# Unread table products on TensorE in the waits of the norms, the channel mixes and the experts' routing

## What was changed

A helper `unread` issues n products of 320 columns of the table `cstb` (bf16) into a PSUM bank; no instruction reads what they write. It is called in four kinds of place on TensorE's program: twelve products ahead of the first wait of each of the eight norms, twelve after the last product of each channel mix, and 18, 56 and 28 at three waits of the experts' routing. Nothing else is changed.

```diff
+        def unread(bank, n):
+
+            for _ in range(n):
+                nc.tensor.matmul(ps[:, bank, 0:320], left, cstb[:, 0:320], start=True, stop=True)
+
         class Norm:
...
             def tensor(self, pe, groups=None):
+                if groups is None or groups[0] == 0:
+                    unread(self.banks[1], 12)
                 for g in groups or range(self.n // 4):
                     pe.wait_ge(self.normed, g + 1)
...
                     value(NC - 1)
+                    unread(0, 12)
...
                     ins.then_inc(logits, 1)
 
+                    unread(0, 18)
                     pe.wait_ge(chosen, 1)
...
+                    unread(0, 56)
                     pe.wait_ge(who_ready, 1)
...
                     ins.then_inc(holders_found, 1)
+                    unread(0, 28)
                     pe.wait_ge(moe_loaded, 48)
                     pe.wait_ge(expert_known, 1)
                     pe.wait_ge(rows_known, 1)
```

## What the kernel has to compute

```python
x = x + _L0_attn_a_ref(_layernorm(x, axis=-1), ...)    # causal softmax attention, 16 heads
x = x + _L0_ffn_ref(_layernorm(x, axis=-1), ...)       # channel mix
x = x + _L0_attn_b_ref(_layernorm(x, axis=-1), ...)    # gated linear attention
x = x + _L0_ffn_ref(_layernorm(x, axis=-1), ...)       # channel mix
x = x + _L1_attn_a_ref(_layernorm(x, axis=-1), ...)    # retention
x = x + _L1_ffn_ref(_layernorm(x, axis=-1), ...)       # 8 experts, each token takes 2
x = x + _L1_attn_b_ref(_layernorm(x, axis=-1), ...)    # lightning attention
x = x + _L1_ffn_ref(_layernorm(x, axis=-1), ...)       # 8 experts, each token takes 2
...
xr = mu_r * x + (1.0 - mu_r) * x_prev                  # channel mix
xk = mu_k * x + (1.0 - mu_k) * x_prev
r = jax.nn.sigmoid(jnp.einsum('btc,dc->btd', xr, W_r))
k = jnp.einsum('btc,dc->btd', xk, W_k)
k_act = jnp.square(jax.nn.relu(k))
out = r * jnp.einsum('btc,dc->btd', k_act, W_v)
...
logits = x @ gate_w                                    # experts
mult, sel = _sparse_mixer_routing(logits)              # the two largest logits and their weights
w = jnp.sum(mult[:, :, None] * (sel[:, :, None] == jnp.arange(E)[None, None, :]), axis=1)
h = jax.nn.silu(jnp.einsum('th,ehf->etf', x, w1)) * jnp.einsum('th,ehf->etf', x, w3)
out = jnp.einsum('etf,efh,te->th', h, w2, w)
```

## The kernel as it stood

| before | |
|---|---|
| time, median of 3 runs | 1183.82 us (1183.71 to 1185.48) |
| time of the profiled execution | 1184.85 us |
| its span | 1183.1 us |
| mean granted clock of TensorE | 0.906 |
| TensorE products, busy | 964.7 us (82%) |
| TensorE weight loads, busy | 495.9 us (42%) |
| VectorE, busy | 808.8 us (68%) |
| ScalarE, busy | 510.1 us (43%) |
| GpSimd, busy | 431.0 us (36%) |

### One profiled run, no edit

One profiled execution on the slowest core, in us unless ns is written; L12 is line 12 of the kernel. 1 busy time (PEld: TensorE's weight loads), 2 busy tenths in 40 slices (PEclk: granted clock), 3 DMA queues, 4 the chain that ended last, 5 costly groups with the idle time before them and its releaser, 6 DMA issues. The chain is left out here.

```text
span 1183.1 us, 17682 instructions
## 1 busy us (share of the span) xinstructions
PE 964.7 (82%) x6003; PEld 495.9 (42%) x6003; DVE 808.8 (68%) x1504; ACT 510.1 (43%) x1048; POOL 431.0 (36%) x506
## 2 busy tenths in 40 slices
PE   5497899999999999769867964599983994399993
PEld 3232322322222332346644423366651664156662
DVE  6886989999888770388987976533347786733335
ACT  5344577687877677432012111133334431123333
POOL 3320110011011111236853871266642785146661
PEclk9598999999999899979978996699996997689997
DMA  5843500000000000332101201011112210111114
GB/s 126 176 93 55 108 2 1 1 2 2 1 2 1 2 3 1 137 94 70 40 0 32 68 9 36 15 44 42 43 35 80 63 37 1 38 32 43 43 43 121
DMA packets 50205, 51.47 MB, mean 44 GB/s; under 512 B 7668, under 2 KB 39804, under 8 KB 50108
## 3 DMA queue, kind: packets, MB, share of 16 engines
q1 hardware_dynamic: 45128, 40.11, 13.5%
q0 software_dynamic: 4992, 10.23, 3.2%
HBM read 33.22 MB, written 16.91 MB: 42 GB/s over the span
## 5 line engine op out<-in xcount | busy, mean ns | idle before, releaser
L724 DVE TENSOR_REDUCE mpart<-ps 128x2 f32<-128x1024 f32 (+3 forms) x320 | 324.8, 1061 | 47.6 <-PE ps L775 29.2
L852 ACT ACTIVATE arena<-ps 128x512 f32<-128x512 f32 (+3 forms) x640 | 291.7, 543 | 132.1 <-PE ps L792 131.6
L792 PE MATMUL ps<-arena 51*128 51x512 bf16 (+3 forms) x640 | 175.2, 357 | 13.2 <-DMA arena<-mrow 6.3
L806 PE MATMUL ps<-arena,w 128*32 128x512 f32 (+3 forms) x1280 | 153.4, 551 | 2.8 <-ACT arena L852 2.1
L775 PE MATMUL ps<-arena 51*128 51x512 bf16 (+3 forms) x640 | 141.5, 361 | 12.1 <-DVE mpart L724 5.8
L694 POOL TENSOR_SCALAR_AFFINE_SELECT arena<-arena 128x512 f32<-128x512 f32 x64 | 40.6, 635 | 299.3 <-ACT arena L852 219.9
L1689 ACT ACTIVATE arena<-ps 128x512 f32<-128x512 f32 x78 | 46.6, 597 | 219.4 <-PE ps L1752 161.0
L1096 POOL TENSOR_TENSOR arena<-arena 128x512 f32<-128x512 f32 x96 | 121.0, 1272 | 46.2 <-DVE arena L1148 45.8
L1599 DVE COPY arena<-ps 128x128 f32<-128x128 f32 x78 | 22.8, 292 | 150.6 <-PE ps L1742 137.5
L792 PEld LDWEIGHTS ps<-arena 51*128 51x128 bf16 x640 | 49.3, 94 | 167.5 <-ACT arena L852 130.4
L1148 DVE TENSOR_TENSOR_SCAN arena<-ps,arena 128x512 f32<-128x512 f32 x96 | 118.3, 1253 | 0.4 <-POOL arena L1101 0.4
(11 more groups left out here) (265 smaller groups left out, 1440.5 us busy)
## 6 DMA issues: line engine op xcount, KB each, us to landing
w<-in_w SPq DMA_DIRECT2D x2, 2048.0 KB, 11.0
arena<-results SPq DMA_DIRECT2D x16, 256.0 KB, 5.1
arena<-q_stack SPq DMA_DIRECT2D x8, 384.0 KB
arena<-k_stack SPq DMA_DIRECT2D x8, 384.0 KB
arena<-g_v SPq DMA_DIRECT2D x9, 256.0 KB, 4.5
arena<-r_v SPq DMA_DIRECT2D x9, 256.0 KB, 3.6
arena<-l_v SPq DMA_DIRECT2D x9, 256.0 KB, 3.6
tokens<-arena SPq DMA_DIRECT2D x8, 256.0 KB, 2.4
```

Of the source, the lines that this page charges most:

```text
L724: nc.vector.tensor_reduce(out=mpart[:, 2 * pl:2 * pl + 2, t, kc], in_=ps[:, bank:bank + 2, 0:width], axis=AX.X, op=ALU.max).then_inc(ring_ ...
L792: nc.tensor.matmul(ps[:, n % ST, off:CH], rows(Ks, j % 2, 2 * g + j // 2, kt * P, (kt + 1) * P), rows(Qs, j % 2, 2 * g + j // 2, c * CH + ...
L806: ins = nc.tensor.matmul(ps[32 * j:32 * j + 32, O, off:CH], vg[kt // (NT // 2)][:, kt % (NT // 2), g * GH + j, :], probs[:, u % 2, j, off: ...
L852: nc.scalar.activation(probs[:, n % 2, j[0], off:CH], ps[:, (GH * n + j[0]) % ST, off:CH], ACT.Exp, scale=float(HD) ** -0.5).then_inc(exp_ ...
```

## Expected

TensorE, slowed by its clock, was taken to bound the experts' stages and pace each stage's opening. Experts 7, mixes 2, linear attentions 1 each and lightning's output norm 0.5 sum to about 12.5 us: 1171.5 us, range 1165 to 1179.

## Timing with the edit

The edit hardly moved the run time (-0.42%).

| | before | after |
|---|---|---|
| time, median of 6 runs | 1183.54 us (1181.50 to 1185.48) | 1178.10 us (1177.38 to 1179.71) |
| ratio to before | | 0.9958 (95% interval 0.9944 to 0.9971) |
| span of the profiled execution | 1183.1 us | 1177.9 us |
| its mean granted clock | 0.906 | 0.933 |
| TensorE products, busy | 964.7 us x6003 | 1009.3 us x6327 |

The account below looks back on a forecast made before the run.

Parts of the forecast that it names:

- the two experts' stages: Both experts' stages, routing and first tile: filling TensorE's waits keeps its clock high and saves 7 us for both.
- The first tile's two leading products: First tile of an experts' stage: L1751 and L1752 run at the high clock and give back about 2 us.
- the faster logits: Experts' routing: the logits save 0.5 us per experts' stage.
- The last piece of the products that find the holders of the seats: Experts' routing, last piece of L1729: saves 0.3 us per experts' stage.
- The 28 products behind that piece: Routing, third wait, of 5.02 us: 28 products take about 4 us at the high clock and fit inside it.
- the channel mixes: Both channel mixes: each can save about 2 us; half counted as the clock may fall in transpose gaps, 2 us together.
- the price of the 18 and the 56 products: Routing's first two waits, 4.27 and 9.79 us: the products take about 2.5 and 8 us at the high clock.
- the bound on an overrun: Routing: 56 products overrun at the low clock, but it ends about 4 us after work resumes; overrun near 1 us.
- its way to a slower kernel: Low-clock products delay eight norms by 0.5 us, two routings overrun 2 to 4 us: about 1191 us; slower, chance 0.07.
- the linear attentions and lightning's output: Openings of three linear attentions save 1 us each; lightning's output norm saves 0.5 us.

Follow-up runs that it names:

- the second profile: The full change measured once more, unchanged, against the kernel before on another chip: 1172.76 us, ratio 0.9923 to 1182.26 us.

## Review

### Why the direction was right and the size wrong

**Main cause of the gain: shown.** The kernel became 5.0 us faster because unread products raise TensorE's granted clock ahead of work that other engines wait for. In the first experts' stage the clock in the wait for VectorE's places went from 0.50 to 1.00 (the two levels are 1.2 and 2.4 GHz), and the first tile's first product from 2.07 to 1.12 us. With the same 324 products cut from 320 to 32 columns the clock stayed at 0.50, the first tile's product at 2.07 us, and the time at 1.0000 of before (0.9988 to 1.0011). So busy time did it, not the added instructions. The Trainium skill (TensorE: Matmul & The Clock Gate, Part 1) puts it so: the slow clock is the default state and activity lifts it. These runs agree.

**Mis-sized: the two experts' stages, forecast 7 us, measured 3.15 in the first profile of the change (364.42 - 361.27) and 4.96 in the second.** This is the largest miss of the sum. The first tile's two leading products gave back nearly what was put on them (2 us forecast; in the first stage TensorE was 1.12 us ahead of the kernel before at the first tile's transpose and 2.83 at the second's). Four other things fell short.

- The choice of experts in the second stage: the faster logits were to bring 0.5 us. The twelve products ahead of that stage's norm ran at the low clock (3.36 us), and the choice came 0.33 us later than before; it was 0.3 to 0.7 us late in every profile that had those products at 320 columns, and 0.1 us early with the routing's products alone.
- The last piece of the products that find the holders of the seats: 0.3 us a stage was forecast, nothing came. It stayed at 0.70 us, as the clock fell while TensorE waited for VectorE piece by piece (1.50 of 5.00 us busy ahead of it, then a clock of 0.53).
- The 28 products behind that piece, forecast as 4 us inside the wait for the gathered rows: they began at this low clock and took 4.80 to 6.40 us in the ten experts' stages of five profiles. In eight of the ten the transpose of the first tile came right behind them, without a wait. It followed the first gather's issue by 2.88 us where they had ended in time in the first profile, and by 3.92 us in the same stage of the second profile, where they took 6.36 us: about 1 us lost.
- The loops over the tiles: in the first profile the lead, 2.84 us from the second tile of the first stage on and 2.53 from the third of the second, shrank by 1.15 and 0.79 us over slow tiles. In the second profile one slow tile took 0.2 us, so those losses belong to the execution and not to the change.

**Failed: the channel mixes, 2 us forecast, nothing found.** Half of 4 us had been counted because the clock might fall in the gaps of the transposes; it fell in both. In the second mix the twelve products ran at the high clock (1.79 us), the clock was 0.98 during the first transposes and 0.50 behind them, and the first product with w_wk, with which a mix's own work begins, took 2.07 us as before; the two mixes took 55.47 us against 55.32. That product began 9.89 to 10.01 us into its stage in all eight profiles, so faster transposes ahead of it bought nothing. With 14 more products in the gaps of each mix it took 1.12 us and the two mixes 51.80 us. So the price of the slow clock was sized well, and the products ahead of the norm don't collect it.

**Right: the price of the 18 and the 56 products, and the bound on an overrun.** The prediction said that the products put into the first two waits of the routing take about 2.5 and 8 us at the high clock and that a late rise of the clock costs an overrun near 1 us. The 18 took 2.61 us and the 56 took 7.77 in both stages; the 28 are told above. One reading of the prediction was loose: before the change the clock fell in the first of the three waits only (0.59 on average from 731 to 735 us of the span) and stayed at 0.50 through the others. And the sum of its way to a slower kernel comes to about 1192 to 1196 us by its own terms, not 1191.

**Right in sum, not in each part: the linear attentions and lightning's output.** Forecast 3 and 0.5 us, measured 2.74 and 0.52 in the first profile, 2.22 and 0.42 in the second. But the 3 were put down as 1 us for each of three stages, with no row behind them, and the first profile has 0.34 us for the gated attention, 1.29 for the retention and 1.12 for the lightning attention; that the sum fits is partly luck. The gated attention was 1.27 us ahead up to its last sixteen products, and these took 3.30 us at a clock of 0.59 instead of 2.38 at 1.00.

**The sum.** In the first profile: mixes +0.15, linear attentions -2.74, output -0.52, experts -3.15, and the unchanged attention +1.06, together -5.20 us, the difference of the spans. The attention spreads over 6 us between executions of this study, with the same code, so its 1.06 is no effect of the change that can be told from chance.

**Open.** In its first measurement the change came out at 0.9958 of before (0.9944 to 0.9971), in its second at 0.9923 (0.9902 to 0.9943). The slow tiles (1.94 us) and the attention (1.06 us against its own profile before) would cover most of the 4 us between them, but only one execution of the first measurement was profiled, and whether the other five had them too was not seen. What starts the slow tiles is not settled either: taking the gathers out of the loop left none, but kernels with all gathers had almost none as well. The routing's products alone measured 0.9942 (0.9912 to 0.9972), between the two; what the products ahead of the norms add is seen in the stages (1.71 us in the linear attentions with those and the mixes' products alone) and not in the whole times.

### What to carry to other kernels

Price a slow clock by one product that the trace holds at both levels, and count only the products on the path; then ask for each stretch between the filler and the paying work whether TensorE is busy enough to hold the clock, because filler ahead of a thinly used stretch is lost (mixes: nothing), while filler inside its gaps pays there (mixes: 2.3 to 3.7 us). Size filler for both levels. Where it begins low it lasts longer than planned (28 products took up to 6.40 us instead of 4 and held up the first tile by about 1 us). Where it begins high it ends sooner: with the mixes' gaps filled, the twelve products ahead of the retention took 1.79 us instead of 3.33, the clock fell behind them, and the retention lost 1.5 to 2.0 us of what the mixes had gained. Test the cause with the same instructions made short: it costs one number and takes the layout of the code out of the question.

### What was not expected

- The clock fell in the second mix while TensorE was working: its busy time was 1.29 of 2.00 us and the longest wait 1.49 us since the filler had ended.
- The clock's state at a stage's start is not the same in every execution. The twelve products ahead of the first mix took 3.16 us in one profile of the change and 1.79 in another. The second product with w_wk of that mix took 1.23 us before and 1.02 us with the routing's products alone, neither with any filler ahead of it. The Trainium skill (TensorE: Matmul & The Clock Gate, Part 1) states that the number of slow products at a kernel's start differs between runs of one kernel; the spread seen here, at a stage's start, is of that kind. Differences near 1 us in one stage of single profiles are therefore within this spread: the two mixes took 55.32 us before, 54.03 with the routing's products alone and 55.80 with the short products.
- The attention, unchanged, took 494.17 to 500.43 us in the profiled executions.
